# Every second down projection in fp16 parts, with other first and last steps, in a four-layer MoE and attention kernel

## Chip, core, metric

One core of a Trainium2 chip runs one program. The metric is device microseconds of that program, the median of several executions. A second number, the span, is what the hardware profiler saw of one execution.

## What is computed

`x` and `ctx_1024` are 64 x 64 tokens of 128 numbers, 4096 tokens in all. Four layers add to `x` one after the other, each through a gate `tanh(g)`:

```python
def _L0_xattn_ref(x, context, Wg, bg, W1, b1, W2, b2):        # A: 2 of 8 experts, 128 -> 512 -> 128
    logits = jnp.einsum('bsd,de->bse', context, Wg) + bg
    scores_topk, idx_topk = jax.lax.top_k(logits, K)
    h = jax.nn.relu(jnp.einsum('bsd,edf->bsef', x, W1) + b1)
    y = jnp.einsum('bsef,efd->bsed', h, W2) + b2
...
def _L0_ffn_ref(hidden_states, gate_w, gate_bias, w_gate, w_up, w_down, sh_gate, sh_up, sh_down):   # B
    g = jax.nn.silu(jnp.einsum('th,eih->tei', h, w_gate))
    u = jnp.einsum('th,eih->tei', h, w_up)
    routed = jnp.einsum('tei,ehi->th', g * u * combine[:, :, None], w_down)
    sg = jax.nn.silu(h @ sh_gate.T)
    shared = sg * (h @ sh_up.T) @ sh_down.T
    return (routed + shared).reshape(B, S, Hd)
```

B has 32 small experts, of which 8 count for a token (`combine` is zero for the others), and a shared one. C (`_L1_xattn_ref`) is attention of 16 heads over each sequence of 64 tokens, D (`_L1_ffn_ref`) a feed-forward layer 128 -> 512 -> 128 with ternary weights and GELU. Every layer gets a layer norm of its input.

## The kernel before

**Layer A runs first**, for all tokens: they are sorted by expert into 39 tiles of 256 rows, and each tile's rows of output go to a table in HBM (`y_slots`). Beside the tiles the weights of the later layers are loaded and split. To split means: `hi` is the value (weights times `WSCALE` = 64) rounded to fp16, by ScalarE, and `lo` is what is left, by VectorE; a product then takes three fp16 matmuls (`split_mm`: hi with hi, hi with lo, lo with hi).

**Layers B, C and D run in 11 bodies** over 8 chunks of 512 tokens (`for i in range(NC + 3)`). Body i does B for chunk i, C for chunk i-1, the end of C and the start of D for chunk i-2, and the end of D for chunk i-3. So bodies 3 to 6 are full, bodies 0 to 2 lack the later layers, body 7 lacks the preparation of a further chunk, and bodies 8 to 10 lack B. Within a body a slot number e runs from 0 to 16, and a table `S` says at which e each step of C, D and of the next chunk stands. Every engine executes its own list strictly in the order written; semaphores make it wait.

**Layer B of one chunk** is 17 steps, 16 pairs of experts and the shared one. For pair e:
`gate_up(e)` (TensorE, two `split_mm`, lines 1651 on) gives gate and up in PSUM; `silu(e)` (ScalarE, 920) the silu of gate; `pair(e)` (VectorE, 1382) up times silu, into `b_su`; `weigh_pair(e)` (GpSimd, 664) that times the routing weights that a DMA spread over the partitions, into the ring `b_act` of 4 buffers; `down(e)` (TensorE, 1679) adds its product with `wdn` to `ps_out`, as 4 fp32 matmuls of 128 columns (two instructions each). TensorE issues `down(e-3)` behind `gate_up(e)`:

```python
            for e in range(NP):
                if has(B):
                    gate_up(B, e)
                    if e >= LAG:
                        down(B, e - LAG)
```

**Between these steps** VectorE has at e = 7 the update of x by C (`c_update`, 1438 and 1441), the statistics of the norm of D (`norm`, 1094 on) and the values of C out of PSUM (`values`, 1402), at e = 13 and 15 the routing of the next chunk (`route_mask`, `route_top`). GpSimd has at the end of a body 8 gathers from `y_slots` for the chunk after the next.

**The first chunk** of B is prepared ahead of body 0, step by step: 8 gathers (GpSimd, 713), their weighting (ScalarE, 896), two adds (GpSimd, 721), the norm, the transposition (TensorE, 1525), the router (`route`), `route_groups(0)` (GpSimd, 650), `route_mask` and `route_top` (VectorE), the transposed routing weights (`comb_T`, `comb_copy`), which go to HBM and are spread from there.

**The end of D** for a chunk: `gelu` of four quarters (ScalarE, 968), `gelu_hi` in two halves (ScalarE, 974), `gelu_lo` in four quarters (GpSimd, 744), `d_out` (TensorE, 1803 and 1804, 32 matmuls), `d_update` (VectorE, 1452 its second half), store.

Of the kernel before, what the change touches and what calls it, by code (L numbers as in the profile page):

```python
# [19 lines left out]

# [77 lines left out]
def build_flamingo(nc, x_d, ctxT_d, g_xattn_d, g_ffn_d, wg_d, bg_d, w1_d, b1_d, w2_d, b2_d,  # L98
# [14 lines left out]
    RING = 4  # L113
    V9 = DK + 1

    with ExitStack() as ctx:
# [283 lines left out]
        def cols(w, a, n):  # L400
# [38 lines left out]
        S = dict(scores0=16, probs_T3=0, weighted=(1, 2), heads_norm=(1, 1), norm_C=0, rstd_C=1,  # L439
# [4 lines left out]
                 route=12, score=12, groups=12, mask=13, top=15, gather=17)  # L444

# [54 lines left out]
        def _(sp):  # L500
# [21 lines left out]
            def load_b_job(n):  # L522
                at = 0
                for (hi, _), src in B_JOBS[n]:
                    w = hi.shape[1]
                    sp.dma_start(b_stage[n % 2][:, at:at + w], src).then_inc(staged[n % 2], 16)
                    at += w

            for k in range(NTILE):
# [5 lines left out]
                if k == WDN_TILE:  # L535
                    sp.dma_start(wdn[:, 0:PAIRS * P], w_down_d).then_inc(wdn_loaded, 16)
# [39 lines left out]
            for i in range(NC + 3):  # L576
                B, E = i, i - 3
                for e in range(PAIRS):
# [4 lines left out]
                    if e == S["d_update"] + 4 and has(E):  # L583
# [7 lines left out]
        def _(pool):  # L591
# [117 lines left out]
            def gather(c, k, j):  # L709
# [40 lines left out]
            combine(0)  # L750
            rstd(nB, 0)
            for j in range(JT):
                for k in range(TOP):
                    gather(1, k, j)
            route_groups(0)

            for i in range(NC + 3):
                B, C, D, E = i, i - 1, i - 2, i - 3
                for e in range(NP):
# [12 lines left out]
                    if has(E) and S["gelu_lo"] <= e < S["gelu_lo"] + 2:  # L772
# [19 lines left out]
        def _(act):  # L792
# [1141 lines left out]
```

## Time and profile before

| what | value |
|---|---|
| time, median of 3 runs | 789.29 us (787.54 to 789.46) |
| the profiled execution's own time | 789.15 us |
| its span | 787.4 us |
| TensorE matmul busy | 643.3 us (82%) |
| VectorE, ScalarE, GpSimd busy | 475.1, 463.5, 463.8 us |
| mean granted TensorE clock | 0.937 of full speed |

The profiled execution is 0.14 us below the median of the runs, so a sum against its time may be read against the median too. Its 1.75 us beyond the span lie ahead of the first and behind the last instruction. Layer A ends at some 203 us, the first chunk's preparation at 249 us, bodies 0 to 7 at some 711 us; the rest are bodies 8 to 10.

### The profile page before, as it was taken

Reading aid. Unit: us, or ns where it says so; the run is one execution under the profiler, and the core shown is the slowest. Engines: PE = TensorE matmul, PEld = TensorE weight load, DVE = VectorE, ACT = ScalarE, POOL = GpSimd, SP = SyncE. Lnnn points to the kernel's source line nnn. Section 1 sums busy time; section 2 is a strip of 40 time slices with the busy share of each in tenths; the row PEclk is TensorE's granted clock in tenths of the full one; section 3 lists DMA queues with packets and bytes.
Section 4 is the critical chain, followed back from the end, with each engine's and each line's share of the span. In section 5 each row is a group of like instructions: output and inputs, shape, how many; then the busy total and the mean of one; then the engine's idle time right before and its main releaser. Section 6 shows DMA issues by size and latency. Waiting matters only on the chain. (4 is left out here: it accounts for less than half of the span.)

```text
span 787.4 us, 18835 instructions
## 1 busy us (share of the span) xinstructions
PE 643.3 (82%) x6780; PEld 481.5 (61%) x6780; DVE 475.1 (60%) x1126; ACT 463.5 (59%) x814; POOL 463.8 (59%) x457
## 2 busy tenths in 40 slices
PE   6144989999226989999999999999999999986653
PEld 6043778788203756767767767767667667764452
DVE  3996787876213454666667667666666765564531
ACT  2662776666032435567675775776676675675733
POOL 3428777683363687758749749739739708604022
PEclk9999999999757999999999999999999999996766
DMA  8511555336213333233233223223223213200000
GB/s 295 213 54 55 141 148 166 74 84 64 63 31 108 110 98 108 69 91 115 62 91 110 67 85 115 68 88 107 77 82 107 82 59 116 74 2 14 2 13 14
DMA packets 52809, 69.32 MB, mean 88 GB/s; under 512 B 9360, under 2 KB 30352, under 8 KB 51824
## 3 DMA queue, kind: packets, MB, share of 16 engines
q1 hardware_dynamic: 48176, 58.81, 24.1%
q0 software_dynamic: 4544, 9.32, 5.8%
q8 instruction: 57, 0.93, 0.5%
q14 instruction: 32, 0.26, 0.1%
HBM read 58.26 MB, written 9.83 MB: 86 GB/s over the span
## 5 line engine op out<-in xcount | busy, mean ns | idle before, releaser
L664 POOL TENSOR_TENSOR b_act<-b_su,stage 128x512 f32<-128x512 f32 x128 | 161.3, 1274 | 107.2 <-DVE b_su L1382 94.2
L1679 PEld LDWEIGHTS ps_out<-wdn,b_act 128*128 128x128 f32 x1088 | 142.8, 194 | 26.3 <-issue 6.2
L1382 DVE TENSOR_TENSOR b_su<-ps,b_silu 128x512 f32<-128x512 f32 x128 | 87.5, 689 | 117.2 <-PE ps L1518 58.8
L1679 PE MATMUL ps_out<-wdn,b_act 128*128 128x128 f32 x1088 | 146.4, 278 | 5.2 <-POOL b_act L664 5.2
L920 ACT ACTIVATE b_silu<-ps 128x512 f32<-128x512 f32 x136 | 81.1, 596 | 99.5 <-PE ps L1518 98.2
L691 POOL DMA_INDIRECT a_rows<-x_rows,slot_token x78 | 96.7, 1240 | 38.4 <-issue 20.9
L713 POOL DMA_INDIRECT stage<-y_slots,idx_u x64 | 61.1, 955 | 39.9 <-DMA y_slots<-a_y 21.7
L877 ACT ACTIVATE a_r<-ps,b1T 128x256 f32<-128x256 f32 x156 | 61.4, 476 | 10.3 <-PE ps L1518 10.0
L1516 PE MATMUL ps<-w,stage 128*128 x312 | 56.1, 219 | 8.1 <-DVE stage L1273 7.3
L744 POOL TENSOR_TENSOR w<-w 128x512 f16<-128x512 f32 x32 | 36.3, 1160 | 34.1 <-ACT w L974 34.1
L1518 PE MATMUL ps<-w,stage 128*128 x312 | 54.3, 219 | 0.0
L1517 PE MATMUL ps<-w,stage 128*128 x312 | 54.3, 218 | 0.0
L1516 PE MATMUL ps<-B_hi,wgu_u 128*128 128x512 f16 x136 | 52.6, 387 | 2.0 <-DVE b_su L1382 2.0
L1516 PE MATMUL ps<-B_hi,wgu_g 128*128 128x512 f16 x136 | 52.6, 387 | 0.0
L1517 PE MATMUL ps<-B_lo,wgu_u 128*128 128x512 f16 x136 | 52.6, 386 | 0.0
L1518 PE MATMUL ps<-B_hi,wgu_g 128*128 128x512 f16 x136 | 52.5, 386 | 0.0
L1517 PE MATMUL ps<-B_lo,wgu_g 128*128 128x512 f16 x136 | 52.3, 385 | 0.0
L1518 PE MATMUL ps<-B_hi,wgu_u 128*128 128x512 f16 x136 | 52.2, 384 | 0.0
L1413 DVE TENSOR_REDUCE c_max<-ps 128x16 f32<-128x1024 f32 x32 | 39.1, 1221 | 19.2 <-PE ps L1733 9.7
L1740 PE MATMUL ps<-ident,w 128*128 128x128 f32 x256 | 36.5, 289 | 15.8 <-ACT w L951 15.8
L1273 DVE TENSOR_TENSOR stage<-a_r,stage 128x1024 f16<-128x1024 f32 x39 | 47.8, 1226 | 1.3
L1271 DVE CAST stage<-a_r 128x1024 f16<-128x1024 f32 x39 | 27.4, 703 | 33.8 <-ACT a_r L877 33.6
(289 smaller groups left out, 1589.2 us busy)
## 6 DMA issues: line engine op xcount, KB each, us to landing
stage<-comb_rows SPq DMA_DIRECT2D x256, 128.0 KB, 3.0
y_slots<-a_y SPq DMA_DIRECT2D x39, 128.0 KB
stage<-a_w SPq DMA_DIRECT2D x2, 1024.0 KB, 11.2
x_rows<-a_rows SPq DMA_DIRECT2D x8, 256.0 KB, 2.3
cxC_f<-ctxT SPq DMA_DIRECT2D x8, 256.0 KB, 3.7
out<-a_r SPq DMA_DIRECT2D x8, 256.0 KB, 3.0
a_rows<-x_rows,slot_token POOLq DMA_INDIRECT x78
a_r<-ctxT SPq DMA_DIRECT2D x1, 1024.0 KB, 5.5
```

The costliest lines, as they stand in the source:

```text
L664: pool.tensor_tensor(b_act[:, n % RING, :], b_su[:, q % RING, :], b_sp[:, q % RING, :], ALU.mult)\
L691: pool.indirect_dma_start(a_rows[:, k % 4, h, :], None, x_rows, at)\
L713: pool.indirect_dma_start(a_yg[:, k, j, :], None, y_slots, at).then_inc(a_gathered, 16)
L877: act.activation(a_r[:, k % 2, f, :], h_bank(k, f), ACT.Relu, bias=b1T[:, bass.ds(expert * FC + f, 1)], scale=1.0 / WSCALE)\
L920: act.activation(b_silu[:, n % 2, :], g_bank(n), ACT.Silu, scale=1.0 / WSCALE)\
L1273: TT(a_hl[:, m % 2, :, :], a_r[:, m % 2, :, :], a_hh[:, m % 2, :, :], ALU.subtract)\
L1382: TT(b_su[:, q % RING, :], u_bank(n), b_silu[:, n % 2, :], ALU.mult).then_inc(b_u_used, 1)
L1413: chain(dve.tensor_reduce(top, s, AX.X, ALU.max))
L1516: pe.matmul(out, w[0], x[0], start=start, stop=False, skip_group_check=shared)
L1517: pe.matmul(out, w[0], x[1], start=False, stop=False, skip_group_check=shared)
L1518: return pe.matmul(out, w[1], x[0], start=False, stop=stop, skip_group_check=shared)
L1679: last = pe.matmul(ps_out[:, t], b_act[:, n % RING, t], wdn[:, e * P:(e + 1) * P], start=(e == 0 and j == 0), stop=(e == NP - 1), skip_gro ...
```

## The change

**One, the down projection.** The pairs with even e (`SPLIT` = 8 of the 16) take fp16 parts. Behind `weigh_pair(e)` ScalarE rounds `b_act` to `b_ah` (`act_hi`, issued at slot e+2 behind `silu(e+2)`), VectorE takes the rest to `b_al` (`act_lo`, issued at slot e+2 behind `pair(e+2)`), and `down(e)` is a `split_mm` for each of the 4 column blocks, 12 fp16 matmuls. The odd pairs and the shared expert stay fp32. Since split weights carry the factor 64, the fp32 ones are scaled by it too, in layer A (two VectorE instructions at tile 24), the update of x uses `tgs` = `tg`/64, and the even pairs' weights are one more load-and-split job in layer A (1024 columns).

**Two, the first chunk.** VectorE adds the gathered rows itself, one block of 128 tokens after the other as its gathers land, and takes the norm's statistics there (`first_rows`); ScalarE's weighting and GpSimd's adds of chunk 0 are gone. `route_groups(0)` stands ahead of the gathers for chunk 1. TensorE does `gate_up` 0 to 3 ahead of `comb_T` (`AHEAD` = 4; it was 1), and VectorE `pair` 0 and 1 between `route_mask` and `route_top`.

**Three, the last bodies.** In bodies 8 to 10 `d_out` and `d_update` stand at e = 9 and not at 5 (`LAST`, `ENDS`). For the last chunk the GELU is split quarter by quarter: ScalarE's `hi` right behind each `gelu`, VectorE's `lo` in place of GpSimd's, and TensorE takes quarter k as soon as it is there (`d_out_quarters`).

The last words of the change's name, the expert number, touch nothing that the diff shows.

```diff
+    SPLIT = PAIRS // 2
+    AHEAD = 4
...
+        wdn_pairs = wdn[:, 0:PAIRS * P].rearrange("p (n o d) -> p n o d", o=2, d=P)
+        wdn16 = wdn[:, 0:PAIRS * P].bitcast(F16).rearrange("p (n o h d) -> p n o h d", o=2, h=2, d=P)[:, :, 0, :, :]
+        w_down_pairs = w_down_d.rearrange("p (n o d) -> p n o d", o=2, d=P)
+        B_JOBS.append([((wdn16[:, :, 0, :], wdn16[:, :, 1, :]), w_down_pairs[:, :, 0, :])])
...
+        LAST = dict(scores0=16, probs_T3=0, weighted=(1, 2), heads_norm=(1, 1), norm_C=0, rstd_C=1,
+                 k_act=8, k_lo=9, masks=11, v_pe=8, v_dve=7, gelu_hi=0, gelu_lo=2, d_out=9, d_update=9, o_T=3,
...
-            combine(0)
             rstd(nB, 0)
+            route_groups(0)
             for j in range(JT):
                 for k in range(TOP):
                     gather(1, k, j)
-            route_groups(0)
...
+            def act_hi(c, e):
+                f = SPLIT * c + e // 2
+                act.wait_ge(b_act_ready, PAIRS * c + e + 1)
+                if f >= 2:
+                    act.wait_ge(b_down_done, NP * ((f - 2) // SPLIT) + 2 * ((f - 2) % SPLIT) + 1)
+                act.activation(b_ah[:, f % 2, :], b_act[:, (NP * c + e) % RING, :], ACT.Copy).then_inc(b_ah_ready, 1)
...
-                    if has(B) and (B, e) != (0, 0):
+                    if has(B) and (B > 0 or e >= AHEAD):
                         silu(B, e)
+                    if has(B) and e >= 2 and e % 2 == 0:
+                        act_hi(B, e - 2)
...
+            def first_rows():
+                for j in range(JT):
+                    dve.wait_ge(a_gathered[j], 16 * TOP)
+                    for k in range(TOP):
+                        chain(STT(out=x_sb[:, j, :], in0=a_yg[:, k, j, :], scalar=a_tw[:, k, j:j + 1], in1=x_sb[:, j, :],
+                                  op0=ALU.mult, op1=ALU.add))
+                        chain.sync()
+                    chain(dve.bn_stats(nB.stats[:, j, :], x_sb[:, j, :]))
...
+            def act_lo(c, e):
+                f = SPLIT * c + e // 2
+                dve.wait_ge(b_ah_ready, f + 1)
+                TT(b_al[:, f % 2, :], b_act[:, (NP * c + e) % RING, :], b_ah[:, f % 2, :], ALU.subtract)\
+                    .then_inc(b_al_ready, 1)
...
+                    if has(B) and (B > 0 or e > 1):
                         pair(B, e)
+                    if has(B) and e >= 2 and e % 2 == 0:
+                        act_lo(B, e - 2)
...
+                f = SPLIT * c + e // 2
+                if e == PAIRS:
+                    pe.wait_ge(b_shared_ready, c + 1)
+                elif e % 2 == 1:
                     pe.wait_ge(b_act_ready, PAIRS * c + e + 1)
                 else:
-                    pe.wait_ge(b_shared_ready, c + 1)
+                    pe.wait_ge(b_ah_ready, f + 1)
+                    pe.wait_ge(b_al_ready, f + 1)
                 for j in range(JT):
                     t = slice(j * P, (j + 1) * P)
+                    if e < PAIRS and e % 2 == 0:
+                        last = split_mm(ps_out[:, t], (b_ah[:, f % 2, t], b_al[:, f % 2, t]),
+                                        (wdn16[:, e // 2, 0, :], wdn16[:, e // 2, 1, :]), start=(e == 0 and j == 0),
+                                        stop=False, shared=True)
+                        continue
...
+            def d_out_quarters(c):
+                for k in range(FC):
+                    pe.wait_ge(d_gl_ready, FC * c + k + 1)
```

The order in which an engine gets its work shows where the added steps stand. First VectorE in a full body, from `pair(7)` to the `lo` of the next chunk's norm; `b_su<-ps` rows are `pair`, `cbuf<-ps_misc` is `values`, `b_al` is `act_lo`. Before:

```order
L1382 TENSOR_TENSOR b_su<-ps,b_silu 128x512
L1438 SCALAR_TENSOR_TENSOR a_r<-ps_misc,bo_bc 128x512
L1441 SCALAR_TENSOR_TENSOR x_sb<-a_r,tg,x_sb 128x512
L1094 BN_STATS D_stats<-x_sb 128x6 x4
L1098 BN_AGGR D_mean_var<-D_stats 128x2 x4
L1100 TENSOR_SCALAR D_neg_mean<-D_mean_var 128x4
L1101 TENSOR_SCALAR D_var_eps<-D_mean_var 128x4
L1402 SCALAR_TENSOR_TENSOR cbuf<-ps_misc,bv 64x64x8 x2
L1382 TENSOR_TENSOR b_su<-ps,b_silu 128x512 x3
L1107 TENSOR_TENSOR B_lo<-ps_misc,B_hi 128x512
```

And in the changed kernel, from the same `values`:

```order
L1488 SCALAR_TENSOR_TENSOR cbuf<-ps_misc,bv 64x64x8 x2
L1461 TENSOR_TENSOR b_su<-ps,b_silu 128x512
L1473 TENSOR_TENSOR b_al<-b_act,b_ah 128x512
L1461 TENSOR_TENSOR b_su<-ps,b_silu 128x512 x2
L1473 TENSOR_TENSOR b_al<-b_act,b_ah 128x512
L1180 TENSOR_TENSOR B_lo<-ps_misc,B_hi 128x512
```

The first `b_al` here is `act_lo` of pair 6: it has moved in behind `pair(8)`, which itself stands behind `c_update`, the norm and `values`.

Second GpSimd at the first chunk, from its 8 gathers (`stage<-y_slots`) on; `b_scb` and `b_pairs` are `route_groups(0)`. Before:

```order
L713 DMA stage<-y_slots,idx_u 128x128 x8
L721 TENSOR_TENSOR x_sb<-stage,x_sb 128x512 x2
L639 TENSOR_TENSOR B_rstd<-B_var_eps,half_pow 128x4
L642 TENSOR_TENSOR B_offset<-B_neg_mean,B_rstd 128x4
L713 DMA stage<-y_slots,idx_u 128x128 x8
L650 TENSOR_TENSOR b_scb<-b_sc,gbias_bc 128x128
```

In the changed kernel:

```order
L753 DMA stage<-y_slots,idx_u 128x128 x8
L679 TENSOR_TENSOR B_rstd<-B_var_eps,half_pow 128x4
L682 TENSOR_TENSOR B_offset<-B_neg_mean,B_rstd 128x4
L690 TENSOR_TENSOR b_scb<-b_sc,gbias_bc 128x128
L693 TENSOR_TENSOR b_pairs<-b_scb 128x32x2
L694 TENSOR_TENSOR b_pairs<-b_scb 128x32x4
L753 DMA stage<-y_slots,idx_u 128x128 x8
```

The two adds are gone, and the router's sums no longer stand behind the second eight gathers.

## Rows read from the trace of the kernel before

**Rows 1.** Windows: 100 us of full bodies; busy us and count of each engine, clock.
```profile
400.00:500.00 100.00, 96.47 (x1008) 69.67 (x1008) 65.26 (x166) 70.11 (x121) 72.84 (x69) 1.00 0.32 98
```

**Rows 2.** Timeline of TensorE, body 4: start, duration, line, operation, [idle before].
```profile
471.23 1.05 PE L1679 MATMUL ps_out<-wdn,b_act 128*128 128x128 f32 x8
...
481.09 1.05 PE L1679 MATMUL ps_out<-wdn,b_act 128*128 128x128 f32 x8
481.98 0.22 PE L1516 MATMUL ps_misc<-watt,ternbuf 128*128 128x128 f16 x1
...
482.65 0.38 PE L1516 MATMUL ps<-cxC_hi,watt 128*128 128x512 f16 x1
...
489.95 1.05 PE L1679 MATMUL ps_out<-wdn,b_act 128*128 128x128 f32 x8
...
492.14 0.39 PE L1516 MATMUL ps<-B_hi,wgu_u 128*128 128x512 f16 x1 [0.49 <-DVE b_su L1382]
...
492.80 1.05 PE L1679 MATMUL ps_out<-wdn,b_act 128*128 128x128 f32 x8
```

**Rows 3.** Timeline of VectorE, body 4: pair 2, values, pairs 8 and 9.
```profile
470.54 0.68 DVE L1382 TENSOR_TENSOR b_su<-ps,b_silu 128x512 f32<-128x512 f32 x1
...
489.98 1.38 DVE L1402 SCALAR_TENSOR_TENSOR cbuf<-ps_misc,bv 64x512 f32<-64x512 f32 x2
491.39 1.29 DVE L1382 TENSOR_TENSOR b_su<-ps,b_silu 128x512 f32<-128x512 f32 x2
```

**Rows 4.** Lines alone: xcount, ns min/median/max, first and last start, form.
```profile
L1273 DVE TENSOR_TENSOR stage<-a_r,stage x39: 1224/1225/1256, 74.8 to 200.4; 128x1024 f16<-128x1024 f32 x39
...
L855 ACT ACTIVATE cxC_hi<-cxC_f x8: 621/630/632, 285.6 to 708.8; 128x512 f16<-128x512 f32 x8
...
L1441 DVE SCALAR_TENSOR_TENSOR x_sb<-a_r,tg,x_sb x8: 750/1540/1598, 364.6 to 761.5; 128x512 f32<-128x512 f32 x8
```

**Rows 5.** Windows behind the wait at 249.26, of the wait at 292.43 and behind it; third number from the right: TensorE's clock.
```profile
250.90:254.10 3.20, 3.20 (x13) 2.32 (x12) 0.69 (x1) 1.76 (x5) 2.97 (x3) 0.50 0.66 200
289.63:292.43 2.80, 0.00 (x1) 0.03 (x1) 0.00 (x0) 0.00 (x0) 2.25 (x3) 0.87 0.93 239
292.43:298.83 6.40, 5.57 (x20) 3.81 (x21) 1.38 (x2) 3.82 (x10) 5.84 (x6) 0.52 0.50 145
```

**Rows 6.** Timeline, first chunk, all engines; the last row is the first down.
```profile
217.76 2.44 ACT L896 ACTIVATE stage<-stage,a_tw 128x128 f32<-128x128 f32 x8 [18.17 <-DMA stage<-y_slots,idx_u]
...
221.82 0.87 DVE L1094 BATCH_NORM_STATS2 B_stats<-x_sb 128x6 f32<-128x128 f32 x4 [17.99 <-POOL x_sb L721]
...
230.14 0.31 ACT L907 ACTIVATE b_sc<-b_th 128x128 f32<-128x128 f32 x1
...
234.71 0.47 POOL L650 TENSOR_TENSOR b_scb<-b_sc,gbias_bc 128x128 f32<-128x128 f32 x1
...
249.26 1.16 PE L1679 MATMUL ps_out<-wdn,b_act 128*128 128x128 f32 x8 [2.45 <-POOL b_act L664]
```

**Rows 7.** Timeline of body 8: the start of d_out, of project, c_update.
```profile
715.86 0.31 PE L1803 MATMUL ps<-wt,w 128*128 128x128 f16 x1
...
718.84 0.22 PE L1516 MATMUL ps_misc<-watt,ternbuf 128*128 128x128 f16 x1
...
720.44 0.68 DVE L1438 SCALAR_TENSOR_TENSOR a_r<-ps_misc,bo_bc 128x512 f32<-128x512 f32 x1
```

**Rows 8.** Timeline of bodies 9 and 10: o_lo, c_update; gelu, gelu_hi, d_out.
```profile
756.65 0.69 DVE L1434 TENSOR_TENSOR ternbuf<-ps_misc,ternbuf 128x512 f16<-128x512 f32 x1 [1.90 <-ACT ternbuf L963]
...
760.83 0.68 DVE L1438 SCALAR_TENSOR_TENSOR a_r<-ps_misc,bo_bc 128x512 f32<-128x512 f32 x1
...
770.72 0.69 ACT L968 ACTIVATE w<-ps_misc,fb_col 128x512 f32<-128x512 f32 x1 [0.62 <-PE ps_misc L1794]
...
773.80 1.99 ACT L974 ACTIVATE w<-w 128x1024 f16<-128x1024 f32 x2
...
779.55 0.26 PE L1803 MATMUL ps<-wt,w 128*128 128x128 f16 x1 [6.37 <-POOL w L744]
```

More of the change, by code:

```diff
@@ L21 @@
+import math
 from contextlib import ExitStack
@@ L426, in build_flamingo, with width, like @@
         ROUND = 12582912.0
+        def width(view):
+            return math.prod(view.shape[1:])
+        def like(flat, view):
+            return flat if len(view.shape) == 2 else flat.rearrange("p (n d) -> p n d", d=P)
         def xt(c, j):
@@ L582, in _ @@
                         load_ctx("C", i)
-                    if e == S["d_update"] + 4 and has(E):
+                    if e == min(S["d_update"] + 4, PAIRS - 1) and has(E):
                         store(E)
@@ L771, in _ @@
                             rstd(nD, D)
-                    if has(E) and S["gelu_lo"] <= e < S["gelu_lo"] + 2:
+                    if 0 <= E < NC - 1 and S["gelu_lo"] <= e < S["gelu_lo"] + 2:
                         gelu_lo(E, 2 * (e - S["gelu_lo"]))
@@ L802, in b_split_hi @@
                 for (hi, _), _ in B_JOBS[n]:
-                    w = hi.shape[1]
-                    last = act.activation(hi, b_stage[n % 2][:, at:at + w], ACT.Copy, scale=WSCALE)
+                    w = width(hi)
+                    last = act.activation(hi, like(b_stage[n % 2][:, at:at + w], hi), ACT.Copy, scale=WSCALE)
                     at += w
@@ L975, in gelu_hi @@
                    .then_inc(d_gh_ready, 1)
-            for k in range(TOP):
-                weigh(0, k)
             normalise(nB, 0)
@@ L981, in _ @@
             score(0)
-            silu(0, 0)
+            for e in range(AHEAD):
+                silu(0, e)
             comb_copy(0)
@@ L1024, in _ @@
                 if has(D):
-                    for k in range(FC - 1):
+                    for k in range(FC):
                         gelu(D, k)
-                if has(D):
-                    gelu(D, FC - 1)
+                        if D == NC - 1:
+                            gelu_hi_quarter(D, k)
                 if has(C):
@@ L1050, in split_lo @@
                 for (hi, lo), _ in job:
-                    w = hi.shape[1]
-                    last = STT(out=lo, in0=src[:, at:at + w], scalar=WSCALE, in1=hi, op0=ALU.mult,
+                    w = width(hi)
+                    last = STT(out=lo, in0=like(src[:, at:at + w], hi), scalar=WSCALE, in1=hi, op0=ALU.mult,
                                op1=ALU.subtract)
@@ L1453, in d_update @@
                     op1=ALU.add).then_inc(d_x_ready, 1)
-            dve.wait_ge(a_x_done, 1)
-            norm(nB, 0)
+            first_rows()
             norm_lo(nB, 0)
             route_mask(0)
+            pair(0, 0)
+            pair(0, 1)
             route_top(0)
@@ L1499, in _ @@
                             route_top(B + 1)
+                if D == NC - 1:
+                    for k in range(FC):
+                        gelu_lo_quarter(D, k)
                 if has(C):
@@ L1794, in d_hidden @@
                 pe.matmul(H_BANK[k], w, nD.lo[:, 0, :], start=False, stop=True).then_inc(d_h_ready, 1)
+            def d_out_quarters(c):
+                take(BANK["d_out"], d_y_used, c + 1)
+                for k in range(FC):
+                    pe.wait_ge(d_gl_ready, FC * c + k + 1)
+                    for j in range(JT):
+                        t = slice(j * P, (j + 1) * P)
+                        w = wt2[:, k * P:(k + 1) * P]
+                        pe.matmul(m("d_out")[:, t], d_gh[:, k, t], w, start=(k == 0 and j == 0), stop=False,
+                                  skip_group_check=True)
+                        last = pe.matmul(m("d_out")[:, t], d_gl[:, k, t], w, start=False, stop=(k == FC - 1),
+                                         skip_group_check=True)
+                last.then_inc(d_y_ready, 1)
             def d_out(c):
@@ L1809, in _ @@
             route(0)
-            gate_up(0, 0)
+            for e in range(AHEAD):
+                gate_up(0, e)
             comb_T(0)
```

75 lines of the change are left out of this document (59 added, 16 removed).

## The prediction

> **What bounds the kernel now.** I read four views: the busy time by windows, the timeline of one full body engine by engine, single lines, and the timelines of the first chunk and of the last bodies.
>
> In the full bodies TensorE is the bound: in 100 us it is busy for 96.47, the other engines for 65 to 73, and its clock is 1.00 throughout, the upper of its two levels (2.4 GHz) [rows 1]. So what TensorE no longer does there is time won, and what it waits for anew is time lost, nearly one to one. The first chunk and the last bodies are chains in which TensorE waits: there the last step of the chain decides, and TensorE's clock behind a long wait.
>
> **Part one, gross.** A fp32 `down` takes 481.98 - 481.09 = 0.89 us; the 12 fp16 matmuls of 128 columns of `project`, the same shape as the new `down`, take 482.65 - 481.98 = 0.67 [rows 2]. That saves 0.22 us for each of 8 pairs in 8 bodies, 1.78 us a body, 14.1 us in all.
>
> **Part one, what it adds.** The new steps have no row. `act_hi` is ScalarE's rounding of 128x512: 0.63 us by the like step. `act_lo` is VectorE's fp16 result from 128x512: half of the 1.225 us of the like step at 1024, so 0.61 to 0.63 [rows 4]. ScalarE and VectorE have the room on average [rows 1]; what counts is whether `act_lo(e)`, in VectorE's list behind `pair(e+2)`, is done when TensorE comes to `down(e)`. That I take place by place from body 4.
>
> `down(6)` started at 489.95 [rows 2]. `act_lo(6)` now stands behind `pair(8)`, which stood behind `values` at 489.98 (1.38 us); the two pairs 8 and 9 took 1.29 us from 491.39 [rows 3]. So `pair(8)` ends at about 492.03 and `act_lo(6)` at about 492.7: TensorE stands still for some 2.75 us in which it had work behind it, `gate_up(10)`. Then come the new `down(6)`, 0.67, and `gate_up(10)`, 1.32 (twice the 492.80 - 492.14 of its second half; the 0.49 us wait inside it goes) [rows 2]. `down(7)` starts at 494.7 and not at 492.80: 1.9 later, the saving of `down(6)` already in it.
>
> `down(0)` started at 471.23 [rows 2]; `pair(2)` at 470.54 took 0.68 [rows 3], and `act_lo(0)` 0.63 more gives 471.85: 0.6 late. `down(12)` is worked out in the same way behind `pair(14)`: 0.5 late. At the other five pairs other matmuls of C and D stand between, and `act_lo` is in time. The body: 1.9 + 0.6 + 0.5 - 7 x 0.22 = **+1.45 us**, four times (bodies 3 to 6): **+5.8**. Bounds: -7.1 (all of the saving, 4 x 1.78, if no `act_lo` is late) and +9 (2.25 a body, if the delay spreads into the steps of C and D behind it).
>
> Body 0 has no steps of C or D ahead of `act_lo(6)`: -1.3 (1.78 less one wait of 0.5). Bodies 1, 2 and 7 have some or all of them: +1.0 each. Together **+1.7**, between -7.1 (4 x -1.78) and +9 (4 x 2.25).
>
> **The clock.** The 2.45 us wait of TensorE that ended at 249.26 [rows 6] was followed by 3.2 us at 0.50, the lower level (1.2 GHz); the wait of 2.80 us that ended at 292.43 by 6.4 us at 0.52 [rows 5]. The shorter waits of the full bodies were followed by no fall [rows 1]. The new wait of 2.75 us is of the long kind, and TensorE is the bound behind it: 3.2 us at half clock do the work of 1.6, so 1.6 us a time, four times **+6.4** (0 if the clock stays, 12.8 if each lasts as long as the second).
>
> **Part two, the first chunk.** The norm's statistics started at 221.82 behind the weighting (217.76, 2.44 us) and the adds; now VectorE does one block after the other as its gathers land, and the last block's two small additions and statistics follow the last gather at 217.7: 4.3 us earlier, by about 219. The scores were done at 230.45 and will be 4.3 earlier, at about 226.1; GpSimd's routing sums, which stood at 234.71 behind the second eight gathers, then start at once: 8.6 us earlier, of which the 4.3 are a part [rows 6]. Against that stand `pair(0)` and `pair(1)` between mask and top, 0.7 to 0.9 each, and `act_hi(0)` with `act_lo(0)` ahead of the first `down`, 1.26. The sum is 8.6 less some 3: the first `down` starts **5.6 us** earlier, at about 243.7 (bounds 4.5 and 8.5, the second if the pairs cost nothing because TensorE is ahead by four `gate_up`).
>
> **Part three, the last bodies.** In body 8, `d_out` held TensorE from 715.86 to 718.84, then came `project`, and `c_update` at 720.44, behind `d_update` on VectorE [rows 7]. With `d_out` and `d_update` moved behind, `project` starts at 715.86; its 12 matmuls take about 1.1 (32 took 2.98), and `c_update` follows at about 717.2: **-3.2**. In body 9 `o_lo` was done at 757.34 and `c_update` came at 760.83; now `project` follows at once, `c_update` at 758.8: **-2.0**. The moved `d_out` then runs while ScalarE normalises for D, and costs nothing as long as that cover is there; if not, up to 3 us come back. In body 10 the four `gelu` started at 770.72, `gelu_hi` took 1.99 from 773.80, `d_out` started at 779.55, released by GpSimd's `gelu_lo` [rows 8] and, with 2.98 for its matmuls, ended at about 782.5. Now ScalarE does 4 x (0.69 + 0.63) from 770.72, to 776.0; VectorE's last quarter is done at 776.7, the last 8 matmuls at about 777.4: **-5.3** with a little less pipeline behind it (bounds -4.5 and -5.6). Part three: **-10.5**.
>
> **Layer A.** One more load-and-split job of 1024 columns and two scalings stand among VectorE's steps. The nearest row is the 1.225 us that VectorE takes for 1024 columns [rows 4]: **+0.8** (0 if VectorE has room there, 2.4 if both stand on the path).
>
> **Sum.** 0.8 - 5.6 - 10.5 + 5.8 + 6.4 + 1.7 = -1.4. The profiled execution took 789.15, so **787.8 us**; it lies 0.14 below the median, which changes nothing. 0.3% is 2.4 us, about what a measurement of this kernel can tell from no change. The forecast is no change that can be measured: two clear gains eaten by waits that the first part brings.
>
> **A rule that speaks against the change.** The second step of the update of x reads two inputs from SBUF (L1441): 0.75 us at the least, but 1.54 in the median [rows 4]. `pair` reads one of its two from PSUM; `act_lo` reads both from SBUF, while GpSimd is at `weigh_pair` for much of the time.
> The Trainium skill ("GPSIMD Engine Reference", Key points) says that GpSimd shares its SBUF interfaces with VectorE, with contention where a VectorE instruction has two SBUF inputs. By that rule the sum would be nearer to rival C; the two durations of L1441 agree with it.
>
> **The rivals.**
> A, the clock holds. Nothing falls behind waits of 2.75 us, since TensorE worked at full rate up to them, while both waits seen in [rows 5] lie where it had worked little. The 6.4 go: **781.4 us**, faster.
> B, `act_lo` is hardly ever late: VectorE's steps ahead of it shift forward in body after body, since TensorE, no longer ahead, has `project` and the values done earlier against them. Then 14.1 of gross saving less a small rest stay, 789.15 + 0.8 - 5.6 - 10.5 - 14.1 = 759.7 at the best; with a third of the waits left, about **769 us**. Against it: `values` and `pair(8)` [rows 3] are bound by VectorE's own work.
> C, slower: each `act_lo` beside a running `weigh_pair` takes as much longer as L1441 did, 0.79 us. It decides at the three places a body where `act_lo` ends the wait: 2.4 us a body, 7 bodies, 17 us, **805 us** if always, **796 us** if half the time. The change is slower from the point where a third of these meet a running `weigh_pair`, and GpSimd is busy 73% [rows 1].
> That the change does not do what it says is hardly possible: its instructions are those of the two orders above.
>
> **Chances.** The forecast 0.34 (its own range 784 to 793), A 0.25, B 0.13, C 0.26, the rest 0.02. Of the forecast 0.11 lies below 786.7, 0.17 within, 0.06 above; A gives 0.22 faster and 0.03 same, B 0.13 faster, C 0.04 same and 0.22 slower, the rest 0.02 slower. Faster 0.46, same 0.24, slower 0.30. The range reaches from 772, which leaves out B's better part, to 800, which leaves out C's worse one.
>
> **What would show it.** In the new profile: a wait of TensorE of 2.5 to 3 us at the sixth `down` of each of bodies 3 to 7, released by `act_lo`; slices of granted clock near 0.50 behind it; none for rival A. `act_lo` at 0.63 us everywhere, or at 1.4 beside `weigh_pair` for rival C. The full body 1.45 + 1.6, some 3 us, longer than before. The first `down` near 243.7, then `c_update` about 3 and 2 us earlier in bodies 8 and 9 against the body's start, and the last `d_update` some 5.3 us earlier against the last `gelu`. A full body shorter than before, or a `down(6)` that waits for nothing, would make the main step wrong.

## The result and the profile after

The changed kernel takes **802.87 us** in the median (799.16 to 806.23, 4 runs), the one before 789.36 beside it: ratio 1.0176, 95% interval 1.0127 to 1.0224. It is slower by 13.5 us, 1.3 to 2.2%; 787.8 was forecast, with a range to 800. The profiled execution took 799.16 us (span 797.4), at the low end of the runs; the runs' mean granted clock falls with their time (0.940 at 799.16, 0.934 at 802.08, 0.929 at 803.65 and 806.23). The profile accounts for 10 us of the loss; the rest lies between executions.

The groups of instructions in the profile show the new steps (busy us, mean ns; then the idle time of that engine ahead of them, and what ended it):

```profile
L1614 PE MATMUL ps_out<-wdn,b_ah 128*128 128x128 f16 x256 | 46.6, 220 | 44.8 <-DVE b_al L1473 44.8
...
L1473 DVE TENSOR_TENSOR b_al<-b_act,b_ah 128x512 f16<-128x512 f32 x64 | 55.1, 861 | 13.8 <-ACT b_ah L970 12.9
...
L970 ACT ACTIVATE b_ah<-b_act 128x512 f16<-128x512 f32 x64 | 40.1, 627 | 21.6 <-POOL b_act L704 21.0
```

TensorE waited 44.8 us for `act_lo` (L1473), VectorE 12.9 for `act_hi` (L970), ScalarE 21.0 for `weigh_pair` (L704). Of the 44.8, 9.2 lie ahead of the very first `down`, where TensorE stood idle before the change too. A saving of 14.1 was bought with the rest.

The timeline of the changed kernel, rows of several engines in order of time: the first chunk, bodies 0 and 1 (the waits on `act_lo`), body 2 (one row), body 5, the last bodies.

```profile
226.65 0.45 POOL L690 TENSOR_TENSOR b_scb<-b_sc,gbias_bc 128x128 f32<-128x128 f32 x1 [5.81 <-ACT b_sc L948]
...
244.30 0.26 PE L1614 MATMUL ps_out<-wdn,b_ah 128*128 128x128 f16 x1 [9.18 <-DVE b_al L1473]
...
260.00 0.22 PE L1614 MATMUL ps_out<-wdn,b_ah 128*128 128x128 f16 x1 [1.24 <-DVE b_al L1473]
...
274.10 0.22 PE L1614 MATMUL ps_out<-wdn,b_ah 128*128 128x128 f16 x1 [0.65 <-DVE b_al L1473]
...
279.00 0.22 PE L1614 MATMUL ps_out<-wdn,b_ah 128*128 128x128 f16 x1 [1.88 <-DVE b_al L1473]
...
291.05 0.22 PE L1614 MATMUL ps_out<-wdn,b_ah 128*128 128x128 f16 x1 [3.76 <-DVE b_al L1473]
...
372.74 0.22 PE L1614 MATMUL ps_out<-wdn,b_ah 128*128 128x128 f16 x1 [3.23 <-DVE b_al L1473]
...
542.17 1.26 POOL L704 TENSOR_TENSOR b_act<-b_su,stage 128x512 f32<-128x512 f32 x1
542.45 1.53 DVE L1473 TENSOR_TENSOR b_al<-b_act,b_ah 128x512 f16<-128x512 f32 x1
544.13 0.22 PE L1614 MATMUL ps_out<-wdn,b_ah 128*128 128x128 f16 x1 [1.42 <-DVE b_al L1473]
...
558.65 0.75 DVE L1527 SCALAR_TENSOR_TENSOR x_sb<-a_r,tg,x_sb 128x512 f32<-128x512 f32 x1
558.76 1.77 POOL L704 TENSOR_TENSOR b_act<-b_su,stage 128x512 f32<-128x512 f32 x1
...
561.66 1.38 DVE L1488 SCALAR_TENSOR_TENSOR cbuf<-ps_misc,bv 64x512 f32<-64x512 f32 x2
563.07 0.69 DVE L1461 TENSOR_TENSOR b_su<-ps,b_silu 128x512 f32<-128x512 f32 x1
563.68 0.68 DVE L1473 TENSOR_TENSOR b_al<-b_act,b_ah 128x512 f16<-128x512 f32 x1
564.51 0.22 PE L1614 MATMUL ps_out<-wdn,b_ah 128*128 128x128 f16 x1 [2.15 <-DVE b_al L1473]
...
580.83 0.22 PE L1614 MATMUL ps_out<-wdn,b_ah 128*128 128x128 f16 x1 [0.77 <-DVE b_al L1473]
...
737.22 0.69 DVE L1524 SCALAR_TENSOR_TENSOR a_r<-ps_misc,bo_bc 128x512 f32<-128x512 f32 x1 [1.27 <-PE ps_misc L1616]
...
776.73 0.69 DVE L1524 SCALAR_TENSOR_TENSOR a_r<-ps_misc,bo_bc 128x512 f32<-128x512 f32 x1 [1.62 <-PE ps_misc L1616]
...
786.69 0.69 ACT L1017 ACTIVATE w<-ps_misc,fb_col 128x512 f32<-128x512 f32 x1 [0.62 <-PE ps_misc L1901]
...
791.78 0.69 DVE L1534 TENSOR_TENSOR w<-w 128x512 f16<-128x512 f32 x1 [0.55 <-ACT w L1023]
...
792.53 0.23 PE L1910 MATMUL ps<-wt,w 128*128 128x128 f16 x1 [0.62 <-DVE w L1534]
```

What to see: GpSimd's sums at 226.65 and the first `down` at 244.30 answer to 234.71 and 249.26 in [rows 6]. Then three waits on `act_lo` in body 5, at `down(0)` (544.13), `down(6)` (564.51) and `down(12)` (580.83), the three places that were named. At `down(6)` VectorE's list reads as foreseen: `values`, `pair(8)`, `act_lo(6)`. Ahead of them the second step of the update of x (558.65) took 0.75 us. The windows behind that wait show the clock (third number from the right); the two above them are a stretch at the start of body 2 and the one behind its wait of 3.23:

```profile
340.20:343.70 3.50, 3.50 (x24) 2.57 (x21) 2.29 (x4) 1.15 (x2) 0.00 (x0) 0.51 0.57 169
...
372.70:380.00 7.30, 7.26 (x61) 5.34 (x62) 3.55 (x6) 4.38 (x8) 6.31 (x5) 1.00 0.28 91
...
564.00:566.00 2.00, 1.49 (x15) 1.05 (x16) 1.05 (x2) 1.90 (x5) 2.00 (x3) 0.89 0.36 131
566.00:568.00 2.00, 2.00 (x7) 1.27 (x6) 0.34 (x1) 1.22 (x3) 1.98 (x2) 0.50 0.30 106
568.00:570.00 2.00, 2.00 (x13) 1.74 (x13) 0.95 (x2) 0.34 (x1) 1.56 (x1) 0.76 0.28 100
```

The ledger, from the first `down` and the starts of `b_update` in the two profiles (us; "forecast" is the prediction's term; a body's last steps on other engines run on behind its `b_update`):

| stretch | before | after | difference | forecast |
|---|---|---|---|---|
| to the first down (layer A, first chunk) | 249.26 | 244.30 | -4.96 | -4.8 |
| body 0 | 34.79 | 37.41 | +2.62 | -1.3 |
| body 1 | 53.93 | 55.53 | +1.60 | +1.0 |
| body 2 | 58.66 | 63.58 | +4.92 | +1.0 |
| bodies 3 to 6 | 244.48 | 258.41 | +13.93 | +12.2 |
| body 7 | 59.62 | 61.26 | +1.64 | +1.0 |
| bodies 8 to 10 | 86.66 | 76.91 | -9.75 | -10.5 |
| sum | 787.4 | 797.4 | +10.0 | -1.4 |

### The profile page after: what moved, and what is told of

Read it like the earlier page. It is cut to its first block and busy times, and to the rows that moved or that the text cites. A ratio compares the mean times of both kernels' runs of the same rounds, so it can differ in the third digit from the quotient of the medians.

```text
span 797.4 us, 19636 instructions
## 1 busy us (share of the span) xinstructions
PE 637.8 (80%) x7036; PEld 464.1 (58%) x7036; DVE 532.7 (67%) x1206; ACT 495.4 (62%) x873; POOL 477.5 (60%) x451
## 5 line engine op out<-in xcount | busy, mean ns | idle before, releaser
L704 POOL TENSOR_TENSOR b_act<-b_su,stage 128x512 f32<-128x512 f32 x128 | 176.0, 1384 | 105.4 <-DVE b_su L1461 99.2
L1786 PEld LDWEIGHTS ps_out<-wdn,b_act 128*128 128x128 f32 x576 | 77.1, 198 | 11.9 <-issue 3.9
L1614 PE MATMUL ps_out<-wdn,b_ah 128*128 128x128 f16 x256 | 46.6, 220 | 44.8 <-DVE b_al L1473 44.8
L1786 PE MATMUL ps_out<-wdn,b_act 128*128 128x128 f32 x576 | 79.6, 283 | 0.0
L1473 DVE TENSOR_TENSOR b_al<-b_act,b_ah 128x512 f16<-128x512 f32 x64 | 55.1, 861 | 13.8 <-ACT b_ah L970 12.9
L1614 PEld LDWEIGHTS ps_out<-wdn,b_ah 128*128 128x128 f16 x256 | 25.1, 98 | 61.3 <-issue 57.4
L970 ACT ACTIVATE b_ah<-b_act 128x512 f16<-128x512 f32 x64 | 40.1, 627 | 21.6 <-POOL b_act L704 21.0
L1614 PE MATMUL ps<-B_hi,wgu_u 128*128 128x512 f16 x136 | 53.3, 392 | 0.0
L1616 PE MATMUL ps<-B_hi,wgu_u 128*128 128x512 f16 x136 | 53.1, 391 | 0.0
## 6 DMA issues: line engine op xcount, KB each, us to landing
stage<-a_w SPq DMA_DIRECT2D x2, 1024.0 KB, 11.2
```

What stands on the lines that cost most here:

```text
L704: pool.tensor_tensor(b_act[:, n % RING, :], b_su[:, q % RING, :], b_sp[:, q % RING, :], ALU.mult)\
L970: act.activation(b_ah[:, f % 2, :], b_act[:, (NP * c + e) % RING, :], ACT.Copy).then_inc(b_ah_ready, 1)
L1473: TT(b_al[:, f % 2, :], b_act[:, (NP * c + e) % RING, :], b_ah[:, f % 2, :], ALU.subtract)\
L1614: pe.matmul(out, w[0], x[0], start=start, stop=False, skip_group_check=shared)
L1616: return pe.matmul(out, w[1], x[0], start=False, stop=stop, skip_group_check=shared)
L1786: last = pe.matmul(ps_out[:, t], b_act[:, n % RING, t], wdn[:, e * P:(e + 1) * P], start=(e == 0 and j == 0), stop=(e == NP - 1), skip_gro ...
```

## The experiments

Each changes the new kernel, unless another is named. Two theories stood at the start: the late `act_lo` is the whole cost of part one (W), or other parts of it cost as well. Times are medians, ratios against the kernel before on the same chip.

**All fp32.** No pair is split; parts two and three stay. (`SPLIT` names the pairs here and below; loads, scaling and the tests of e follow it.)

```diff
-    SPLIT = PAIRS // 2
+    SPLIT = ()
```

> All 16 down projections fp32 again, parts two and three of the change kept (the scaling of the weights by 64 too). Theory W (parts two and three give what they were priced at, and part one alone costs): the new kernel's profile shows the first down 5.0 us earlier than before and the last three bodies 9.75 us shorter; without act_hi and act_lo ahead of the first down some 1 us more, so 773 to 774 us, and full bodies of 61.1 us again. Rival V (parts two and three bring trouble of their own into the full bodies): above 778 us. Rival L (the costs of part one lie in layer A or the weights): about 800 us.

779.36 us (773.99 to 781.91), ratio 0.990 (0.986 to 0.994). The profiled execution took 773.99, with the first `down` at 243.13, bodies 3 and 4 of 61.12 and 61.11, the last three bodies in 75.6: as theory W had it. The other three runs are 5 to 8 us longer and lie where rival V was put; in the traced execution the full bodies show no trouble, of the others there is no trace. So parts two and three give 10 us in the median, 15 in the profile, and part one costs all of that and more.

**No act_lo.** The low part of the activations is left out.

```diff
-                        act_lo(B, e - 2)
...
-                    pe.wait_ge(b_al_ready, f + 1)
...
+            dve.memset(b_al[:, :, :], 0.0).then_inc(b_al_ready, 1)
...
+            pe.wait_ge(b_al_ready, 1)
```

> The new kernel with act_lo left out: b_al is set to zero once and the down projection multiplies with it, so the low part of the activations is missing from the result; the 12 matmuls and act_hi stay. Theory W (the late act_lo is the whole cost): no wait ahead of an even down beyond some tenths, full bodies of 61.1 - 1.8 = 59.3 us, 759 to 763 us. Rival H (act_hi on ScalarE, which delays silu, costs as well): full bodies above 60.5 us and 768 us or more. Rival M (the fp16 matmuls themselves save nothing in place): full bodies of 61 us, 774 us.

767.33 us (766.29 to 767.63), ratio 0.973 (0.970 to 0.977): 35 us below the new kernel. So `act_lo` and its waits are the loss. But body 4 takes 60.51, not 59.3, nearer to rival H than to theory W: two waits, shown here, are larger than before, and a third, 0.20 for VectorE's `D_lo`, is new.

```profile
462.81 0.63 PE L1622 MATMUL ps<-ident,C_xn 128*128 128x128 f32 x4 [0.39 <-ACT C_xn L881]
...
482.50 0.39 PE L1613 MATMUL ps<-B_hi,wgu_u 128*128 128x512 f16 x1 [0.79 <-DVE b_su L1461]
```

The first is new and ScalarE's, whose list `act_hi` has made longer; the second was 0.49 [rows 2]. With no `act_lo` at all, only 0.6 of the 1.78 us a body come home.

**Values behind act_lo(6).**

```diff
-                 k_act=8, k_lo=9, masks=11, v_pe=8, v_dve=7,
+                 k_act=8, k_lo=9, masks=11, v_pe=8, v_dve=8,
```

> The new kernel with VectorE's values one slot later, behind pair(8) and act_lo(6), in bodies 1 to 7. Theory W with the clock: the wait at down(6) falls by the 1.38 us of values, from 2.15 to about 0.8, the clock no longer falls behind it (1.7 us), so 3.1 us less in each of some 5 bodies: about 15 us less than the new kernel, 786 to 789 us. Rival K (the fall of the clock is not from this wait): only 1.4 a body, 795 us. Rival Q (values are late for what waits for them): no gain, 800 us or more.

792.68 us (788.15 to 797.26), ratio 1.0043 (1.0008 to 1.0079), some 10 us below the new kernel. In body 4:

```profile
497.47 0.22 PE L1614 MATMUL ps_out<-wdn,b_ah 128*128 128x128 f16 x1 [1.22 <-DVE b_al L1473]
...
502.73 0.22 PE L1614 MATMUL ps_out<-wdn,b_ah 128*128 128x128 f16 x1 [0.51 <-DVE b_al L1473]
```

The wait at `down(6)` falls from 2.14 to 1.22, not to 0.8, and one of 0.51 appears at `down(8)`, where there was none. The clock stays at 1.00 behind all of these waits in bodies 3 to 6; one fall (465 to 468) lies at a body's start. The median lies between theory W (786 to 789) and rival K (795), and the bodies say why: body 3, without a fall of the clock in either kernel, took 63.03 for 63.31, while bodies 5 and 6, which had one in the new kernel and have none here, took 63.26 and 63.03 for 65.18 and 64.98. So most of the gain in the full bodies is the clock, as W had it; the wait itself gave back little, since part of it moves on to the next pair.

**Five pairs.** Only the pairs without a wait in the new kernel's full bodies.

```diff
-    SPLIT = PAIRS // 2
+    SPLIT = (2, 4, 8, 10, 14)
```

> fp16 parts for pairs 2, 4, 8, 10 and 14 only, where the new kernel's full bodies show no wait ahead of down; 0, 6 and 12 fp32 like the odd ones; parts two and three kept. Theory W: the saving of 0.22 us for five pairs stays, 5 x 0.22 x 8 = 8.9 us below the kernel with all fp32, so about 765 us (body 0 may keep some waits, 1 to 2 us). Rival P (the waits move to other pairs): 773 us or more, with waits of the same size at other downs.

779.67 us (778.21 to 786.44), ratio 0.990 (0.987 to 0.994): no better than all fp32, bodies 3 and 4 at 61.48 and 61.65. Rival P was right in the main; the waits on `act_lo`, 1.66 us in body 4 for 4.11, are smaller but still eat the saving of 1.1:

```profile
477.21 0.22 PE L1617 MATMUL ps_out<-wdn,b_ah 128*128 128x128 f16 x1 [0.55 <-DVE b_al L1476]
...
496.43 0.22 PE L1617 MATMUL ps_out<-wdn,b_ah 128*128 128x128 f16 x1 [1.11 <-DVE b_al L1476]
```

These are `down(2)` and `down(8)`. In the new kernel they were in time, it seems, only because TensorE had been held up just ahead, at 0 and at 6; the wait of 0.51 at `down(8)` above, where the one at 6 was shorter, fits that.

**Downs later.** TensorE takes the downs two by two in even slots, so an even one comes a slot later.

```diff
-                        if e >= LAG:
-                            down(B, e - LAG)
+                        if e >= 4 and e % 2 == 0:
+                            down(B, e - 4)
+                            down(B, e - 3)
```

> The new kernel, its down projections issued by TensorE in even slots only: behind gate_up(e) down(e-4), of fp16 parts, and down(e-3); so each down of an even pair comes one slot later, 1.3 us or more behind gate_up and the odd ones where they were. Theory W (the path gate_up(e+2), silu, pair, act_lo is longer than the one gate_up between it and down(e)): the waits on act_lo vanish but for some tenths, full bodies as in the kernel without act_lo, 60.5 to 61 us, 766 to 772 us. Rival B (VectorE and GpSimd have become the bound): the same time is waited elsewhere, full bodies above 63 us, 785 us or more.

793.58 us (792.98 to 793.85), ratio 1.0045 (1.0028 to 1.0062): 9 us better than the new kernel, 14 worse than all fp32. The waits on `act_lo` are gone from the full bodies, which still take 63.87. Rival B was right. Body 4:

```profile
474.54 0.63 PE L1623 MATMUL ps<-ident,C_xn 128*128 128x128 f32 x4 [1.06 <-ACT C_xn L881]
...
495.57 0.39 PE L1614 MATMUL ps<-B_hi,wgu_u 128*128 128x512 f16 x1 [1.51 <-DVE b_su L1461]
...
510.33 0.41 PE L1840 MATMUL ps<-cbuf,c_qh 32*64 32x256 f16 x8 [1.32 <-DVE D_lo L1180]
```

Each is what stood behind an `act_hi` or `act_lo` in a list: `C_xn` behind `act_hi(0)` on ScalarE, `pair(8)` behind VectorE's delayed chain, `D_lo` behind `act_lo(12)`. In the kernel without `act_lo` the three were 0.39, 0.79 and 0.20.

**Lo sooner.** `act_hi` and `act_lo` one slot earlier.

```diff
-                    if has(B) and e >= 2 and e % 2 == 0:
-                        act_lo(B, e - 2)
+                    if has(B) and e % 2 == 1:
+                        act_lo(B, e - 1)
```

> The new kernel with act_hi(e) and act_lo(e) one slot sooner, behind silu(e+1) and pair(e+1), and so ahead of c_update and values. Theory W: no wait on act_lo at down(6), and few at the others, full bodies 60.5 to 61.5 us, 766 to 775 us. Rival G (weigh_pair(e) and act_hi(e) are not done by then, so VectorE and ScalarE stand still ahead of the next pair and silu): waits of VectorE on b_ah in every second slot, TensorE waits on silu and pair, full bodies above 63 us, 785 us or more.

842.43 us (839.59 to 843.45), ratio 1.066 (1.063 to 1.069). Rival G; the page:

```profile
L1473 DVE TENSOR_TENSOR b_al<-b_act,b_ah 128x512 f16<-128x512 f32 x64 | 65.2, 1018 | 103.2 <-ACT b_ah L970 103.2
...
L970 ACT ACTIVATE b_ah<-b_act 128x512 f16<-128x512 f32 x64 | 40.4, 631 | 128.5 <-POOL b_act L704 128.5
```

Two engines stand still, ScalarE 128 us for `weigh_pair` and VectorE 103 for `act_hi`, with everything else in their lists behind. The place for `act_lo` is bounded on both sides.

**One input.** `act_lo` reads `b_act` alone and writes zeros.

```diff
-                TT(b_al[:, f % 2, :], b_act[:, (NP * c + e) % RING, :], b_ah[:, f % 2, :], ALU.subtract)\
+                TS(b_al[:, f % 2, :], b_act[:, (NP * c + e) % RING, :], 0.0, None, ALU.mult)\
```

> The new kernel in which act_lo, at the same place and behind the same waits, reads b_act alone and writes zeros (the low part is missing from the result), so that it has one SBUF input and not two. Theory C (two inputs collide with GpSimd): the 23 of 64 act_lo above 0.75 us (up to 1.53) all fall to their shortest duration, weigh_pair's long ones (1.65 to 1.77 against 1.27) too, the wait at down(0) falls from 1.2 to about 0.5, the one at down(6) by a few tenths only, full bodies 63 to 64 us, 790 to 796 us. Rival N (the long ones come from something else than the inputs): durations and 800 us as in the new kernel. If the one-input form is also shorter when undisturbed, by that much less still.

800.61 us (799.29 to 802.09), within the new kernel's spread. The line alone, and `pair` of the new kernel beside it for comparison (ns minimum, median, maximum):

```profile
L1473 DVE TENSOR_SCALAR b_al<-b_act x64: 410/421/1444, 244.3 to 711.5; 128x512 f16<-128x512 f32 x64
```

```profile
L1461 DVE TENSOR_TENSOR b_su<-ps,b_silu x128: 677/691/693, 230.1 to 707.3; 128x512 f32<-128x512 f32 x128
```

The undisturbed time falls from 0.69 to 0.42, but 23 of the 64 are still over 0.1 us longer than the shortest, up to 1.44, at much the same places. So the collision beside GpSimd is real (`pair`, with one input in PSUM, is never above 0.693), but two SBUF inputs are not its only condition, and expectation C failed. The traces show what decides: which of the two began first. In the new kernel each of the 24 lengthened `act_lo` began while a GpSimd instruction on 128x512 was running and ended 0.55 us behind that one's end (542.17 and 542.45 above: 543.43 and 543.98); of the 40 others only two began beside such an instruction, in its last 0.02 us. The other way round, 32 `weigh_pair` that began while an `act_lo` ran took 1.64 to 1.73 us for 1.27, and ended 1.12 to 1.14 behind its end. With one input it is the same: 23 of 23, each ending 0.28 to 0.29 behind. The Trainium skill ("GPSIMD Engine Reference", Key points) names two conditions, two SBUF inputs or a 2-port performance mode; the shorter 0.42 us would fit the second, but no run here shows which mode it ran in.

The wait at `down(6)` did not fall but rose (2.54 in body 4 for 2.14): the second step of the update of x, which stands ahead of `act_lo(6)` in VectorE's list, now began 0.41 us after the start of a `weigh_pair` and took 1.41 us; in the new kernel it began 0.11 ahead of one and took 0.75.

**Idle step**, twice: all fp32, but VectorE does a subtraction that nobody waits for at the places of `act_lo`; first with fp16 inputs, then with one fp32, as long as `act_lo`.

```diff
+                        dve.wait_ge(b_al_ready, 2 + PAIRS // 2 * B + e // 2 - 1)
+                        TT(b_al[:, 0, :], b_al[:, 1, :], b_ah[:, 1, :], ALU.subtract).then_inc(b_al_ready, 1)
```

> All 16 down projections fp32 (as in the kernel all fp32), but VectorE does at the places of act_lo a subtraction of the same shape and types on a buffer of zeros that nobody waits for. Theory V (after the kernel with later downs: VectorE's list has no room at some places, so that 0.7 us more in it is waited for elsewhere): full bodies longer than 61.1 us, by 1 to 2.5 us, with waits of TensorE on pair (gate_up(10)), on C_xn and on D_lo, about 10 to 20 us more than the kernel all fp32. Theory W alone (only the path through act_lo into down counts): full bodies of 61.1 to 61.4 us, no more than 2 us in all.

> The kernel with the idle step, now with a fp32 and an fp16 input as act_lo has them, so that it lasts as long as act_lo (0.69 us undisturbed, up to 1.5 beside GpSimd; with both inputs fp16 it was 0.42); all down projections fp32. Theory V' (the mere time in VectorE's list, 55 us in all, is waited for): full bodies of 61.6 us or more, with waits on pair(8) and D_lo as in the kernel with later downs. Theory W' (what is waited for is the chain weigh_pair, act_hi, act_lo, which makes ScalarE and VectorE stand still in their lists; the time of the step alone fits into gaps): full bodies of 60.5 to 61.2 us, no more than 775 to 780 us.

775.52 us (773.88 to 778.29) and 783.58 us (778.58 to 784.54), ratios 0.984 (0.981 to 0.988) and 0.990 (0.986 to 0.993), against 0.990 for all fp32.

```profile
L1567 DVE TENSOR_TENSOR b_al<-b_al,b_ah x64: 409/422/1323, 234.4 to 685.2; 128x512 f16<-128x512 f16 x64
```

```profile
L1567 DVE TENSOR_TENSOR b_ah<-b_al,b_ah x64: 677/703/1530, 235.7 to 691.1; 128x512 f16<-128x512 f32 x64
```

Body 4 takes 60.62 and 61.59 (61.11 without a step). The first is against V, but its step is short. The second is the fair likeness of `act_lo`, and lies at the bound that had been set for V' (61.6), though not with the waits that V' named: TensorE waits 0.48 for GpSimd's `gelu_lo` and 0.26 for `D_lo`, and not for `pair(8)`. The step on VectorE alone, with what it does to GpSimd's steps beside it, costs 0.5 us a body, of the 2.8 by which the kernel with later downs is longer than all fp32 although its TensorE has 1.78 less to do. The rest comes with what the idle step lacks: `act_hi`, and the waits of one engine on the other along `weigh_pair`, `act_hi`, `act_lo`. How it splits between these was not tried.

**act_lo on GpSimd**, with later downs.

```diff
-                        act_lo(B, e - 2)
...
+                        weigh_pair(B, e)
+                    if has(B) and e >= 2 and e % 2 == 0:
+                        act_lo(B, e - 2)
```

> The kernel with later downs, act_lo done by GpSimd behind weigh_pair(e+2) and not by VectorE. Theory V: VectorE's list is that of the kernel without act_lo again, the waits on pair, C_xn and D_lo fall back to 0.4, 0.8 and 0.2 us, full bodies 60.5 to 61.5 us, 766 to 773 us. Rival G (GpSimd has no room either: 1.15 us eight times a body beside weigh_pair): waits on b_al at down or on pair behind a late weigh_pair, full bodies above 63 us, 785 us or more.

839.17 us (835.71 to 844.67), ratio 1.064 (1.060 to 1.067). Rival G; GpSimd has no room: TensorE waits 59.5 us for it, 10.4 of them ahead of the first `down`, then most often some 2 us at a time.

```profile
L1614 PE MATMUL ps_out<-wdn,b_ah 128*128 128x128 f16 x256 | 47.0, 221 | 59.5 <-POOL b_al L711 59.5
```

**Three pairs**, twice: 4, 10, 14, then 13 for 14.

```diff
-    SPLIT = PAIRS // 2
+    SPLIT = (4, 10, 14)
```

> fp16 parts for pairs 4, 10 and 14 only, those at which the kernel with five pairs showed no wait on act_lo; the rest fp32; parts two and three kept. Theory W: 3 x 0.22 us saved a body, full bodies of 60.4 to 60.6 us, 5 us below the kernel all fp32. Theory V: each act_lo costs VectorE's list as much as it saves TensorE, full bodies 61.0 to 61.5 us, no gain. Rival P (the waits move to the pairs that are left): waits on b_al of 0.5 us or more at two of the three, full bodies above 61.1 us.

> fp16 parts for pairs 4, 10 and 13: as the kernel with three pairs, but 13 for 14, since 14 was waited for in bodies 0 and 1 (2.1 and 1.2 us, the clock fell behind the first) because act_lo(14) stands behind route_top there. Theory W (a pair costs nothing where the gap between pair(e+2) and down(e) is longer than act_lo): full bodies of 60.0 us, body 0 at 34.2 and not 38.2, body 1 at 53.5 to 54, 769 to 772 us. Rival P: act_lo(13), ahead of the second half of route_top, delays comb_T and the next chunk, bodies 60.5 or longer, 775 us.

774.63 us (772.13 to 777.74), ratio 0.982 (0.979 to 0.985), and 773.70 us (768.72 to 776.20), ratio 0.978 (0.975 to 0.982). Body 4 of the first takes 59.98 without any wait on `act_lo`; more than the 0.66 saved, since the wait ahead of the second half of `gate_up(10)` is gone too. With 14, body 0 took 38.18, with one late `act_lo`, and TensorE's clock stood at 0.51 over the 3.5 us behind it:

```profile
276.04 0.26 PE L1617 MATMUL ps_out<-wdn,b_ah 128*128 128x128 f16 x1 [2.09 <-DVE b_al L1476]
```

With 13 it is 35.0, and no `act_lo` is waited for in any body; bodies 3 to 6 took 59.96 to 60.88, but the median lies above the 769 to 772 that were expected. The second version beats the kernel before by 2.2% and the new one by more; against all fp32 the intervals of the ratios do not meet. It is not told apart from the first.

## Why the prediction was wrong

**What held.** Parts two and three: -4.96 and -9.75 against -4.8 (with layer A) and -10.5. That they came so near is in part luck: in the profiles of the other kernels with the same part three the last three bodies took 75.6 to 82.1 us, which is 4.6 to 11.0 less than before. Within the last, body 8 gave -3.0 (737.22 behind the `b_update` at 720.49, against 19.70 before) and body 9 only -0.9 of the -2.0 (39.51 between the two `c_update`, 40.39 before [rows 7, 8]); VectorE waits 1.62 for `project` there. In body 10 the last `lo` starts 5.09 us behind the first `gelu` (5.3 was worked out) and TensorE's last quarter 5.84 behind it; `d_out` began 8.83 behind it before [rows 8]. The three late places of a full body and VectorE's order there were as worked out.

The wait at `down(6)` was 2.15 and not 2.75, for one thing because the update of x ahead of it took 0.75 us and not the 1.54 of before. The clock fell to 0.50 for some 3.4 us behind it in three of bodies 3 to 6 (not in body 3). So rival A, the clock holds, fell, and so did B. But the length of the wait alone does not decide, as the forecast had it: behind the 3.23 in body 2 the clock stayed at 1.00. And the +13.93 for +12.2 is two misses that partly cancel: body 3, without a fall, took 2.20 more and not 1.45, so four bodies make 8.8 for the forecast 5.8, and 5.1 are left for the clock, for 6.4.

**The step that failed** is the term for bodies 0, 1, 2 and 7, "+1.7", of which 10.8 came: 9.1 of the 11.4 us that the profile lies above the sum. It went wrong twice. Body 0 was said to gain 1.3, since it has no steps of C or D ahead of `act_lo`. But without them TensorE, too, has nothing between `gate_up(e+2)` and `down(e)` but `down(e-1)` and one `gate_up`: body 0 had waits of 1.24, 0.65 and 1.88, at `down` 6, 12 and 14. Body 2 was given +1.0 as a lighter case; it has VectorE's steps for C and for the start of D ahead of `act_lo(6)`, but not the end of D, which on TensorE is the 32 matmuls of `d_out`. So against body 4 TensorE arrived 0.8 us sooner after the `b_update`; `act_lo(6)` was done 0.3 later, the update of x having taken 1.84 us; and TensorE waited 3.23 at 372.74, the longest of these waits in bodies 2 to 7.

The clock blurs two of these bodies. Some 1.7 us of body 2's +4.92 are the clock: 0.51 over the 3.5 us from 340.2, behind no wait on `act_lo` in that body, where it was 1.00 before; no run shows why. Body 1 had as much luck the other way: a wait of 3.76 at 291.05 stood where 2.80 had stood before [rows 5], but the low clock behind it lasted 3.4 us and not 6.8, so that +1.60 looks near to the +1.0.

**Mis-sized beside it:** `act_lo`, 0.69 undisturbed for 0.63; and `down(0)`, a wait of 1.2 to 1.4 for 0.6, because `act_lo(0)` took 1.3 to 1.5 us: it began beside a running `weigh_pair`. That is rival C's mechanism, at one of its three places a body; at the other two `act_lo` took 0.68. In all, 24 of the 64 were lengthened, by 11.2 us together (55.1 less 64 x 0.686). C's time (796 to 805) is thus the measured one, but for another reason in the main; and with the shorter form of `act_lo` the time moved little.

**What stays open:** the 3.7 us between the profiled execution and the median. The runs' mean clocks, lower in the three longer runs, point to TensorE's clock; where it was lower isn't shown, as only one execution was traced.

What the experiments add to the reading: the forecast priced `act_lo` as a point at which TensorE waits. The kernels with other places and other pairs show a chain of four steps on three engines, `pair`, `weigh_pair`, `act_hi`, `act_lo`, longer than the gap that the order leaves it. Later downs, an earlier `act_lo` or another engine move the wait to the next one in some list; only taking out pairs, down to those with a wide gap in every body, made it vanish.

## What to carry to other kernels

An engine that is busy 96% of the time profits from fewer cycles only as far as the others deliver sooner: without `act_lo` altogether, the full bodies kept 0.6 of the 1.78 us that TensorE had been spared. Before splitting an operand on the way, measure for each place the gap between the last step that feeds the split and its use, in the thinnest body and not in the typical one, and split only where the gap holds. Where steps of VectorE and GpSimd run into each other, see which of the two begins first: here the second one took longer. And judge each part by itself: here two good changes hid under a bad one.

## What had not been expected

An idle subtraction of 0.42 us on VectorE made full bodies shorter, 60.62 against 61.11 (bodies 3 and 4; 5 and 6 were 61.7, with the clock lower in both), and the wait of 0.49 ahead of `gate_up(10)` vanished. Here too the order of two starts decides. With all fp32 the second step of the update of x began 0.28 us after the start of a `weigh_pair`; with the idle step it began 0.11 ahead of it, was 0.8 us shorter, and `values` and `pair(8)` followed sooner. Body 4 of both kernels, all fp32 first:

```profile
480.47 1.27 POOL L706 TENSOR_TENSOR b_act<-b_su,stage 128x512 f32<-128x512 f32 x1
480.75 1.55 DVE L1530 SCALAR_TENSOR_TENSOR x_sb<-a_r,tg,x_sb 128x512 f32<-128x512 f32 x1
```

```profile
480.18 0.75 DVE L1530 SCALAR_TENSOR_TENSOR x_sb<-a_r,tg,x_sb 128x512 f32<-128x512 f32 x1
480.29 1.77 POOL L706 TENSOR_TENSOR b_act<-b_su,stage 128x512 f32<-128x512 f32 x1
```

The kernels with three pairs have the short form as well (0.75), the one without `act_lo` the long one (1.40), and with it the wait of 0.79. So part of what the kernels differ by is this one meeting, which nobody had placed.

And the last three bodies, the same code, took 75.6 to 82.0 us in the profiles of the kernels with none or three pairs split. The one with 82.0 was at a granted clock of 0.50 in every slice from 720 to 756; the one with 75.6 had two stretches at full clock between 713 and 744.
